# Attention stage: from 3 score banks, 3 banks of transposed tiles and 2 output banks to 4, 3 and 1, with transposes 5 tiles behind

## The chip, the cores and the metric

One core of a Trainium2 chip runs the whole program. The metric is the device time of one execution in microseconds (us). The engines are TensorE (PE in the profile, with its weight loads as PEld), VectorE (DVE), ScalarE (ACT), GpSimd (POOL) and the DMA queues that SyncE (SP) issues.

## The reference, cut to what matters

The program is two layers over x of 8 x 512 x 128. The part that the change touches is the attention of the second layer, 16 heads of 8, with scores multiplied by a decay mask per head ahead of the softmax:

```python
q = proj(Wq, bq); k = proj(Wk, bk); v = proj(Wv, bv)        # (B, H, S, D) = (8, 16, 512, 8)
attn_scores = jnp.einsum('bhqd,bhkd->bhqk', q, k) / jnp.sqrt(jnp.float32(D))
...
attn_scores = attn_scores * decay_mask[None]
attn_probs = jax.nn.softmax(attn_scores, axis=-1)
out = jnp.einsum('bhqk,bhkd->bhqd', attn_probs, v)
out = out.transpose(0, 2, 1, 3).reshape(B, S, H * D)
return jnp.einsum('bse,fe->bsf', out, Wo) + bo
```

## The kernel before

The attention is the last stage, from about 642 us to the end. It is cut into 512 units (`LAST`), 64 for each of the 8 batches: a unit is one head and one tile of 128 queries against all 512 keys. The order of work is written out by hand: every engine runs a loop over n, and does in iteration n the things listed here.

- TensorE: the score matmul of unit n (L1803) into one of the score banks; in two of eight iterations half of a group's value passes (L1765); then four 128x128 transposes (L1822) of the exponentials of unit n - BACK into one of three banks, `bank_of`.
- VectorE: the mask pass (L1866), which multiplies the scores by the mask, writes them to `sm` and reduces them to the row maximum `mx`; in every second iteration the copy (L1874) of the transposed tiles of unit n - BACK, where that is odd, to `pT` (a part of `y_all`).
- GpSimd: the negated maximum `nmx` (L1898).
- ScalarE: in every second iteration the same copy for even units (L1835), ahead of the exponential of unit n (L1853), which writes `pr`.

`sm`, `mx` and `nmx` are rings of 4. A group is 8 units (4 heads, 2 query tiles), 64 groups in all. Its value passes multiply the padded values by the group's transposed tiles. They are 16 matmuls in the program, which the profile records as 32, each on 32 columns of the array (`32 * j`). Groups 0 to 3 of a batch gather in bank 6, groups 4 to 7 in bank 7. ScalarE copies each of these (L1848, `pv`), TensorE turns it into rows (L1776), VectorE divides by the sums (L1879, L1884); once a batch TensorE turns the result back (L1784), ScalarE copies it (L1841), TensorE projects it (L1792) and VectorE adds it to x (L1889). These insertions are the table `EXTRA`, at the units `SUM_AT`, `BACK_AT` and `OUT_AT`; they take banks of the same ring as the transposed tiles. `wait_read` holds TensorE until the bank used three uses ago has been read.

The waits that the prediction speaks of are TensorE's: for the score bank to be free, for the exponentials that it transposes, for the copies of all eight tiles of a group ahead of its value passes, and for the output bank to be copied out:

```python
if n >= 3:
    pe.wait_ge(D["mx_ok"], n - 2)
...
pe.wait_ge(D["pr_ok"], k + 1)
...
pe.wait_ge(D["by_dve"], 4 * group + 4)
...
if q in (0, 4) and b:
    pe.wait_ge(D["pv_ok"], 2 * b - 1 + q // 4)
```

Of the kernel before, what the change touches and what calls it, by code (L numbers as in the profile page):

```python
# [24 lines left out]
ACT = mybir.ActivationFunctionType  # L25
AX = mybir.AxisListType.X

P = 128
NB, S, DM = 8, 512, 128
# [138 lines left out]
def two_layers_kernel(nc, ins, out):  # L168
    ctx = ExitStack()
    with ctx:  # L170
# [26 lines left out]
        ident = sb("ident", [P, P])  # L197
# [87 lines left out]
        with ExitStack() as work:  # L285
            wb = in_scope(work)
# [990 lines left out]
        AHEAD = 8  # L1277
# [398 lines left out]
        with ExitStack() as work:  # L1676
            wb = in_scope(work)
            LAST = NB * AH * NT
            LATE = 28
            BACK = 3  # L1680
            GROUPS = LAST // 8
            PV_AT = (13, 17)
            SUM_AT = (44, 64 + 12)
            BACK_AT = 64 + 16
            OUT_AT = 64 + 22
            sm = wb("sm", [P, 4, S])
            pr = wb("pr", [P, 4, S])
            mx = wb("mx", [P, 4])
            nmx = wb("nmx", [P, 4])
            pv = wb("pv", [P, 2, S])  # L1690
# [20 lines left out]
            def extra_before(k):  # L1711

                return sum(at <= k for at, _, _ in EXTRA)

            def bank_of(k):

                return banks[3 + (k + extra_before(k)) % 3]

            def bank_of_extra(x):

                return banks[3 + (EXTRA[x][0] + x) % 3]

            def moved_out(m):

# [15 lines left out]
            @block.tensor  # L1740
            def _(pe):
                def wait_read(use):

                    for x, (at, what, i) in enumerate(EXTRA):
                        if at + x == use:
                            pe.wait_ge(D[{"rows": "att_ok", "back": "aT_ok", "out": "x_ok"}[what]], i + 1)
                            return
                    for m in range(max(0, use - len(EXTRA)), min(use + 1, LAST)):
                        if m + extra_before(m) == use:
                            pe.wait_ge(D["by_dve"] if m % 2 else D["by_act"], m // 2 + 1)  # L1750

                def weighted(group, part):

                    b, q = divmod(group, 8)
                    hh, half = q // 2, q % 2
                    if part == 0:
                        pe.wait_ge(D["by_act"], 4 * group + 4)
                        pe.wait_ge(D["by_dve"], 4 * group + 4)
                        if q == 0:
                            pe.wait_ge(vp_ok, b + 1)  # L1760
                        if q in (0, 4) and b:
                            pe.wait_ge(D["pv_ok"], 2 * b - 1 + q // 4)
                    for kt in (2 * part, 2 * part + 1):
                        for j in range(4):
                            i = pe.matmul(banks[6 + hh // 2][32 * j:32 * j + 32, half * 256:half * 256 + 256],  # L1765
                                          vpad[:, b % 2, kt, 4 * j + hh], pT[:, group % 2, j, kt],
                                          start=(kt == 0 and q in (0, 4)), stop=True, skip_group_check=True)
                    if part:
                        i.then_inc(D["pv_ps"], 1)

                def as_rows(x, i):

                    wait_read(EXTRA[x][0] + x - 3)
                    pe.wait_ge(D["pv_ok"], i + 1)
                    for t in range(NT):
                        ins_ = pe.transpose(bank_of_extra(x)[:, t * P:(t + 1) * P], pv[:, i % 2, t * P:(t + 1) * P], ident[:])  # L1776
                    ins_.then_inc(D["rows_ps"], 1)

                def turned_back(x, b):

                    wait_read(EXTRA[x][0] + x - 3)
                    pe.wait_ge(D["att_ok"], 2 * b + 2)
                    for t in range(NT):
                        i = pe.transpose(bank_of_extra(x)[:, t * P:(t + 1) * P], att[:, t], ident[:])  # L1784
                    i.then_inc(D["back_ps"], 1)

                def projected(x, b):

                    wait_read(EXTRA[x][0] + x - 3)
                    pe.wait_ge(D["aT_ok"], b + 1)  # L1790
                    for t in range(NT):
                        i = pe.matmul(bank_of_extra(x)[:, t * P:(t + 1) * P], aT[:, t * P:(t + 1) * P], w_att[:], start=True,  # L1792
                                      stop=True)
                    i.then_inc(D["y_ps"], 1)

                for n in range(LAST + LATE):
                    if n < LAST:
                        s, qt, h = unit(n)
                        if qt == 0 and s % 4 == 0:
                            pe.wait_ge(qk_in[s % AHEAD // 4], 128 * (s // AHEAD) + 128)  # L1800
                        if n >= 3:
                            pe.wait_ge(D["mx_ok"], n - 2)
                        pe.matmul(banks[n % 3], qx[:, s % AHEAD, qt * P:(qt + 1) * P], kx[:, s % AHEAD], start=True,  # L1803
                                  stop=True).then_inc(D["s_ps"], 1)
                    for part, at in enumerate(PV_AT):
                        if n % 8 == at % 8 and 0 <= (n - at) // 8 < GROUPS:
                            weighted((n - at) // 8, part)
                    k = n - BACK
                    for x, (at, what, i) in enumerate(EXTRA):
                        if at == k and what == "rows":  # L1810
                            as_rows(x, i)
                        if at == k and what == "back":
                            turned_back(x, i)
                        if at == k and what == "out":
                            projected(x, i)
                    if 0 <= k < LAST:
                        use = k + extra_before(k)
                        if use >= 3:
                            wait_read(use - 3)
                        pe.wait_ge(D["pr_ok"], k + 1)  # L1820
                        for kt in range(NT):
                            i = pe.transpose(bank_of(k)[:, kt * P:(kt + 1) * P], pr[:, k % 4, kt * P:(kt + 1) * P], ident[:])  # L1822
                        i.then_inc(D["t_ps"], 1)

            @block.scalar
            def _(act):
                nc.scalar.preload_act_table(ACT.Exp)
                for n in range(LAST + LATE):
                    m = n - BACK
                    if 0 <= m < LAST and m % 2 == 0:  # L1830
                        act.wait_ge(D["t_ps"], m + 1)
                        if m >= 16:
                            act.wait_ge(D["pv_ps"], m // 8 - 1)
                        into, of = moved_out(m)
                        nc.scalar.copy(into, of).then_inc(D["by_act"], 1)  # L1835
                    for x, (at, what, i) in enumerate(EXTRA):
                        if what == "back" and n == at + BACK:
                            act.wait_ge(D["back_ps"], i + 1)
                            if i:
                                act.wait_ge(D["y_ps"], i)  # L1840
                            nc.scalar.copy(turned_tiles(aT[:]), bank_of_extra(x).rearrange("p (t c) -> p t c", t=NT)).then_inc(D["aT_ok"], 1)  # L1841
                    for jj, at in enumerate(SUM_AT):
                        b, rest = divmod(n - at + 1, 64)
                        if rest == 0 and 0 <= b < NB:
                            act.wait_ge(D["pv_ps"], 8 * b + 4 * jj + 4)
                            if b:
                                act.wait_ge(D["rows_ps"], 2 * b - 1 + jj)
                            nc.scalar.copy(pv[:, jj], banks[6 + jj]).then_inc(D["pv_ok"], 1)  # L1848
                    if n < LAST:
                        act.wait_ge(D["sm_ok"], n + 1)  # L1850
                        if n >= 4:
                            act.wait_ge(D["t_ps"], n - 3)
                        nc.scalar.activation(pr[:, n % 4], sm[:, n % 4], ACT.Exp,  # L1853
                                             bias=nmx[:, n % 4:n % 4 + 1]).then_inc(D["pr_ok"], 1)

            @block.vector
            def _(dve):
                for n in range(LAST + LATE):
                    if n < LAST:
                        s, qt, h = unit(n)  # L1860
                        dve.wait_ge(D["s_ps"], n + 1)
                        if n >= 4:
                            dve.wait_ge(D["pr_ok"], n - 3)
                        dve.sem_inc(gap, 1)
                        first = (NT - 1 - qt) * P
                        nc.vector.tensor_tensor_reduce(sm[:, n % 4], banks[n % 3], mask[:, h, first:first + S], 1.0, -3e38,  # L1866
                                                       ALU.mult, ALU.max, mx[:, n % 4:n % 4 + 1]).then_inc(D["mx_ok"], 1)
                    m = n - BACK
                    if 0 <= m < LAST and m % 2:
# [77 lines left out]
```

## Time and profile before

| | us |
|---|---|
| median of 3 runs | 1180.88 (1180.35 to 1182.16) |
| the profiled execution | 1181.02 |
| its span, first to last instruction | 1179.3 |
| one batch of the attention, steady state | 65.57 |
| TensorE / VectorE / ScalarE busy in that batch | 64.70 / 61.58 / 60.29 |

The span lacks 1.7 us of the execution's time. Busy time of TensorE includes matmuls that wait in the array behind others, so 64.70 of 65.57 does not say that it had no free time; the starts of its instructions do. Of the 40 slices of the page one is 29.5 us, and the attention fills the last 18.

### The profile page before, as it was taken

The page shows a single profiled execution, that of the slowest core. Times are in us where ns is not written, and L with a number is a line of the kernel's source. Part 1 is how long each engine was busy: PE and PEld are TensorE (multiplying, and loading weights), DVE is VectorE, ACT ScalarE, POOL GpSimd, SP SyncE. Part 2 cuts the span into 40 slices and gives each one's busy share as a digit, 9 for nine tenths or more (in the row PEclk, how much of TensorE's full clock was granted, in tenths as well). Part 3 has the DMA queues.
Part 4 walks back from the last instruction along what each step waited for, and adds up shares of the span by engine and source line. Part 5 has one row for each costly group of instructions (what it writes and reads, how often), then busy time and mean ns, then how long its engine had stood idle before and what let it go on. Part 6 is the DMA issues. An engine that isn't in the chain of part 4 may idle for free. (4 is left out here: it accounts for less than half of the span.)

```text
span 1179.3 us, 27398 instructions
## 1 busy us (share of the span) xinstructions
PE 1060.3 (90%) x8135; PEld 737.4 (63%) x8143; DVE 981.7 (83%) x3363; ACT 761.6 (65%) x1537; POOL 296.0 (25%) x757
## 2 busy tenths in 40 slices
PE   6999999969999946777767999999999999999997
PEld 4787777759766634454434666666666666666664
DVE  6777777759777656888987999999999999999996
ACT  3444444413455534445434999999999999999995
POOL 2444444540000044322400221222222222212211
PEclk9999999979999977899988999999999999999999
DMA  6411111110222212342332011111111111111110
GB/s 185 140 46 46 46 48 49 51 46 11 59 82 77 83 47 87 106 127 86 98 120 69 29 36 41 50 39 43 35 49 42 42 37 34 51 42 45 34 45 11
DMA packets 79668, 71.14 MB, mean 60 GB/s; under 512 B 11897, under 2 KB 73234, under 8 KB 79522
## 3 DMA queue, kind: packets, MB, share of 16 engines
q1 hardware_dynamic: 75026, 59.92, 16.6%
q0 software_dynamic: 4496, 9.45, 2.7%
q8 instruction: 70, 1.15, 0.4%
q14 instruction: 76, 0.62, 0.2%
HBM read 42.47 MB, written 26.87 MB: 59 GB/s over the span
## 5 line engine op out<-in xcount | busy, mean ns | idle before, releaser
L1853 ACT ACTIVATE pr<-sm,nmx 128x512 f32<-128x512 f32 x512 | 355.7, 721 | 36.8 <-POOL nmx L1898 32.0
L1866 DVE CUSTOM_DVE_ANT_0 sm<-bank,mask 128x512 f32<-128x512 f32 x512 | 341.2, 685 | 31.9 <-PE bank L1803 20.9
L1822 PE MATMUL bank<-ident,pr 128*128 128x128 f32 x2048 | 319.5, 278 | 9.8 <-ACT pr L1853 5.1
L1822 PEld LDWEIGHTS bank<-ident,pr 128*128 128x128 f32 x2048 | 235.2, 141 | 119.8 <-issue 86.6
L1898 POOL TENSOR_SCALAR nmx<-mx 128x1 f32<-128x1 f32 x512 | 106.6, 208 | 473.2 <-DVE mx L1866 400.2
L1803 PE MATMUL bank<-kx,qx 72*128 72x512 bf16 x512 | 195.6, 383 | 3.5 <-PEq L1307 3.0
L1874 DVE COPY y_all<-bank 128x512 f32<-128x512 f32 x256 | 175.7, 686 | 1.6 <-PE bank L1822 1.6
L1835 ACT COPY y_all<-bank 128x512 f32<-128x512 f32 x256 | 146.3, 571 | 6.8 <-PE bank L1822 5.7
L1765 PE MATMUL bank<-y_all,vpad 128*32 128x256 f32 x2048 | 136.8, 385 | 0.9 <-DVE y_all L1874 0.9
L1379 POOL DMA_INDIRECT ffn<-ys_d,slots x64 | 61.3, 958 | 248.2 <-POOLq L1000 160.0
L1430 PE MATMUL bank<-ew,x2T 128*128 128x512 f32 x128 | 71.4, 698 | 31.9 <-DVEq L1637 31.9
L1765 PEld LDWEIGHTS bank<-y_all,vpad 128*32 128x32 f32 x2048 | 53.8, 109 | 63.1 <-issue 41.1
L1161 ACT ACTIVATE sg<-bank 128x256 f32<-128x256 f32 x104 | 39.9, 383 | 70.0 <-PE bank L1097 36.1
L427 POOL DMA_INDIRECT xs_d<-xn_all,slots x64 | 67.6, 1057 | 47.8 <-DVE slots L776 30.7
L1634 DVE SCALAR_TENSOR_TENSOR x<-bank,gw,x 128x128 f32<-128x128 f32 x256 | 69.0, 342 | 6.1 <-PE bank L1430 5.5
L1097 PE MATMUL bank<-w,xT_s 128*128 x144 | 73.9, 595 | 0.0
L1430 PEld LDWEIGHTS bank<-ew,x2T 128*128 128x128 f32 x128 | 26.0, 215 | 66.0 <-DVEq L1637 38.6
L1176 DVE COPY xT_s<-bank 128x128 f32<-128x128 f32 x104 | 30.1, 290 | 40.9 <-PE bank L1081 40.7
L1803 PEld LDWEIGHTS bank<-kx,qx 72*128 72x128 bf16 x512 | 49.9, 98 | 4.9 <-issue 3.8
L1121 PEld LDWEIGHTS bank<-w,eoT 128*128 128x128 f32 x288 | 38.0, 192 | 22.0 <-issue 21.9
L1256 DVE TENSOR_TENSOR eo<-sg,bank 128x256 f32<-128x256 f32 x104 | 43.6, 419 | 3.2 <-ACT sg L1161 2.1
L1121 PE MATMUL bank<-w,eoT 128*128 x288 | 44.3, 277 | 1.1 <-ACT eoT L1153 1.1
(293 smaller groups left out, 1648.2 us busy)
## 6 DMA issues: line engine op xcount, KB each, us to landing
qx<-q_d SPq DMA_DIRECT2D x128, 72.0 KB
kx<-k_d SPq DMA_DIRECT2D x128, 72.0 KB
mask<-mirror_d SPq DMA_DIRECT2D x16, 448.0 KB, 5.0
q_d<-parts SPq DMA_DIRECT2D x40, 128.0 KB
xr<-xs_d SPq DMA_DIRECT2D x72, 64.0 KB, 1.8
ys_d<-yo SPq DMA_DIRECT2D x72, 64.0 KB, 1.7
xs_rows_d<-xs SPq DMA_DIRECT2D x8, 512.0 KB, 2.6
k_d<-parts SPq DMA_DIRECT2D x24, 128.0 KB
```

Source lines behind the costliest of these rows:

```text
L1097: ins_ = pe.matmul(banks[k % 3], xT_s[:, k % 4], w13[:, bass.ds(slot[k], 1)].rearrange("p a m h -> p (a m h)"), start=True, stop=True)
L1121: ins_ = pe.matmul(banks[4 + k % 2][:, 0:DM], by[:, k % 3, m * P:(m + 1) * P], w, start=(m == 0), stop=(m == 1))
L1430: i = pe.matmul(banks[2 * (t % 2) + j][:], x2T[:, t * P:(t + 1) * P], ew[:, 4 * j:4 * j + 4].rearrange("p e o -> p (e o)"), start=True, st ...
L1634: i = own2.did(nc.vector.scalar_tensor_tensor(xt, banks[2 * j + e // 4][:, (e % 4) * P:(e % 4 + 1) * P], gw[:, t, e:e + 1], xt, ALU.mult, ...
L1765: i = pe.matmul(banks[6 + hh // 2][32 * j:32 * j + 32, half * 256:half * 256 + 256], vpad[:, b % 2, kt, 4 * j + hh], pT[:, group % 2, j, k ...
L1803: pe.matmul(banks[n % 3], qx[:, s % AHEAD, qt * P:(qt + 1) * P], kx[:, s % AHEAD], start=True, stop=True).then_inc(D["s_ps"], 1)
L1822: i = pe.transpose(bank_of(k)[:, kt * P:(kt + 1) * P], pr[:, k % 4, kt * P:(kt + 1) * P], ident[:])
L1835: nc.scalar.copy(into, of).then_inc(D["by_act"], 1)
L1853: nc.scalar.activation(pr[:, n % 4], sm[:, n % 4], ACT.Exp, bias=nmx[:, n % 4:n % 4 + 1]).then_inc(D["pr_ok"], 1)
L1866: nc.vector.tensor_tensor_reduce(sm[:, n % 4], banks[n % 3], mask[:, h, first:first + S], 1.0, -3e38, ALU.mult, ALU.max, mx[:, n % 4:n % 4 ...
L1874: nc.vector.tensor_copy(into, of).then_inc(D["by_dve"], 1)
L1898: nc.gpsimd.tensor_scalar(nmx[:, n % 4:n % 4 + 1], mx[:, n % 4:n % 4 + 1], -1.0, None, ALU.mult).then_inc(D["sm_ok"], 1)
```

## The change

Five things, in the attention alone. The score matmul rotates over banks 0 to 3 in place of 0 to 2, and so waits for the mask pass of unit n - 4 in place of n - 3. `BACK` is 5 in place of 3, so the transposes and their copies come two iterations later, and `pr` is a ring of 7 (`HELD`) in place of 4. The three banks of transposed tiles move up by one. All eight groups of a batch gather in bank 7 alone. Both halves of a group's value passes stand in one iteration, n = 8 * group + 15, in place of 13 and 17. The insertions move by two iterations with the rest.

```diff
-            LATE = 28
-            BACK = 3
+            LATE = 30
+            BACK = 5
+            HELD = BACK + 2
-            PV_AT = (13, 17)
-            SUM_AT = (44, 64 + 12)
-            BACK_AT = 64 + 16
-            OUT_AT = 64 + 22
+            PV_AT = (15, 15)
+            SUM_AT = (46, 64 + 14)
+            BACK_AT = 64 + 18
+            OUT_AT = 64 + 24
-            pr = wb("pr", [P, 4, S])
+            pr = wb("pr", [P, HELD, S])
...
-                return banks[3 + (k + extra_before(k)) % 3]
+                return banks[4 + (k + extra_before(k)) % 3]
...
-                        if q in (0, 4) and b:
-                            pe.wait_ge(D["pv_ok"], 2 * b - 1 + q // 4)
+                        if q in (0, 4) and group:
+                            pe.wait_ge(D["pv_ok"], 2 * b + q // 4)
...
-                            i = pe.matmul(banks[6 + hh // 2][32 * j:32 * j + 32, half * 256:half * 256 + 256],
+                            i = pe.matmul(banks[7][32 * j:32 * j + 32, half * 256:half * 256 + 256],
...
-                        if n >= 3:
-                            pe.wait_ge(D["mx_ok"], n - 2)
-                        pe.matmul(banks[n % 3], qx[:, s % AHEAD, qt * P:(qt + 1) * P], kx[:, s % AHEAD], start=True,
+                        if n >= 4:
+                            pe.wait_ge(D["mx_ok"], n - 3)
+                        pe.matmul(banks[n % 4], qx[:, s % AHEAD, qt * P:(qt + 1) * P], kx[:, s % AHEAD], start=True,
...
-                            nc.scalar.copy(pv[:, jj], banks[6 + jj]).then_inc(D["pv_ok"], 1)
+                            nc.scalar.copy(pv[:, jj], banks[7]).then_inc(D["pv_ok"], 1)
...
-                        if n >= 4:
-                            act.wait_ge(D["t_ps"], n - 3)
-                        nc.scalar.activation(pr[:, n % 4], sm[:, n % 4], ACT.Exp,
+                        if n >= HELD:
+                            act.wait_ge(D["t_ps"], n - HELD + 1)
+                        nc.scalar.activation(pr[:, n % HELD], sm[:, n % 4], ACT.Exp,
```

On TensorE before, where group 4 of the second batch begins its value passes. L1822 are transposes (one waiting and three behind it), L1803 scores, L1765 value passes, L1776 the turning of `pv` into rows:

```order
L1822 MATMUL bank<-ident,pr 128x128 [waits d_pr_ok,d_by_dve]
L1822 MATMUL bank<-ident,pr 128x128 x3
L1803 MATMUL bank<-kx,qx 128x512 [waits d_mx_ok]
L1822 MATMUL bank<-ident,pr 128x128 [waits d_pr_ok,d_by_act]
L1822 MATMUL bank<-ident,pr 128x128 x3
L1803 MATMUL bank<-kx,qx 128x512 [waits d_mx_ok]
L1765 MATMUL bank<-y_all,vpad 32x256 [waits d_pv_ok,d_by_dve,d_by_act]
L1765 MATMUL bank<-y_all,vpad 32x256 x7
L1822 MATMUL bank<-ident,pr 128x128 [waits d_pr_ok,d_by_dve]
L1822 MATMUL bank<-ident,pr 128x128 x3
L1803 MATMUL bank<-kx,qx 128x512 [waits d_mx_ok]
L1822 MATMUL bank<-ident,pr 128x128 [waits d_pr_ok,d_by_act]
```

The same place after (L1823, L1804 and L1766 are these lines, one further down):

```order
L1823 MATMUL bank<-ident,pr 128x128 [waits d_pr_ok,d_by_act]
L1823 MATMUL bank<-ident,pr 128x128 x3
L1804 MATMUL bank<-kx,qx 128x512 [waits d_mx_ok]
L1766 MATMUL bank<-y_all,vpad 32x256 [waits d_pv_ok,d_by_dve,d_by_act]
L1766 MATMUL bank<-y_all,vpad 32x256 x15
L1823 MATMUL bank<-ident,pr 128x128 [waits d_pr_ok,d_by_dve]
L1823 MATMUL bank<-ident,pr 128x128 x3
L1804 MATMUL bank<-kx,qx 128x512 [waits d_mx_ok,qk_in1]
L1823 MATMUL bank<-ident,pr 128x128 [waits d_pr_ok,d_by_act]
L1823 MATMUL bank<-ident,pr 128x128 x3
L1804 MATMUL bank<-kx,qx 128x512 [waits d_mx_ok]
```

The eight value passes and the eight that came four scores later now stand together behind one score. Their first waits for the same semaphores, but `d_pv_ok` now stands for the copy of groups 0 to 3 of the same batch, and not for one that ran half a batch earlier.

On ScalarE after, around that copy (L1849 is `pv`, L1836 the copy of transposed tiles, L1854 the exponential); it is in iteration 109, and the value passes above are in iteration 111:

```order
L1854 ACTIVATE pr<-sm,nmx 128x512 [waits d_t_ps,d_sm_ok] x2
L1836 COPY y_all<-bank 128x4x128 [waits d_pv_ps,d_t_ps]
L1854 ACTIVATE pr<-sm,nmx 128x512 [waits d_t_ps,d_sm_ok] x2
L1836 COPY y_all<-bank 128x4x128 [waits d_pv_ps,d_t_ps]
L1849 COPY pv<-bank 128x512 [waits d_rows_ps,d_pv_ps]
L1854 ACTIVATE pr<-sm,nmx 128x512 [waits d_t_ps,d_sm_ok] x2
```

The copy of `pv` keeps its place behind a copy of transposed tiles and ahead of two exponentials; what has moved against it is TensorE's waiting block, two iterations later, where before the next user of the bank came half a batch later.

## Rows read from the trace of the kernel before

**Rows 1.** The page: engines over the span, and TensorE's granted clock in tenths.

```profile
PE 1060.3 (90%) x8135; PEld 737.4 (63%) x8143; DVE 981.7 (83%) x3363; ACT 761.6 (65%) x1537; POOL 296.0 (25%) x757
...
PEclk9999999979999977899988999999999999999999
```

**Rows 2.** Busy time by stretch: one batch of the attention.

```profile
863.36:928.93 65.57, 64.70 (x598) 42.58 (x597) 61.58 (x166) 60.29 (x100) 14.26 (x69) 1.00 0.13 42
```

**Rows 3.** The chain that ended last, in order of time: start, us, what.

```profile
863.36 1.09 PE bank L1792 x8
867.12 1.00 PE bank L1765 x16
...
875.05 1.00 PE bank L1765 x16
...
928.93 1.09 PE bank L1792 x8
```

**Rows 4.** Timeline of TensorE: start, us, line, operation, count.

```profile
935.95 0.63 PE L1822 MATMUL bank<-ident,pr 128*128 128x128 f32 x4
936.41 0.38 PE L1803 MATMUL bank<-kx,qx 72*128 72x512 bf16 x1
936.72 1.07 PE L1765 MATMUL bank<-y_all,vpad 128*32 128x256 f32 x16
937.72 0.66 PE L1822 MATMUL bank<-ident,pr 128*128 128x128 f32 x4
938.21 0.38 PE L1803 MATMUL bank<-kx,qx 72*128 72x512 bf16 x1
938.43 0.60 PE L1822 MATMUL bank<-ident,pr 128*128 128x128 f32 x4
938.87 0.38 PE L1803 MATMUL bank<-kx,qx 72*128 72x512 bf16 x1
```

**Rows 5.** Timeline of VectorE over the same stretch.

```profile
936.54 0.68 DVE L1866 CUSTOM_DVE_ANT_0 sm<-bank,mask 128x512 f32<-128x512 f32 x1
...
937.15 0.69 DVE L1874 COPY y_all<-bank 128x512 f32<-128x512 f32 x1
937.75 0.68 DVE L1866 CUSTOM_DVE_ANT_0 sm<-bank,mask 128x512 f32<-128x512 f32 x1
...
938.82 0.69 DVE L1866 CUSTOM_DVE_ANT_0 sm<-bank,mask 128x512 f32<-128x512 f32 x1 [0.38 <-PE bank L1803]
```

**Rows 6.** Timeline of ScalarE over the same stretch.

```profile
935.08 1.52 ACT L1853 ACTIVATE pr<-sm,nmx 128x512 f32<-128x512 f32 x2
936.50 0.56 ACT L1835 COPY y_all<-bank 128x512 f32<-128x512 f32 x1
937.08 1.33 ACT L1853 ACTIVATE pr<-sm,nmx 128x512 f32<-128x512 f32 x2
938.41 0.58 ACT L1835 COPY y_all<-bank 128x512 f32<-128x512 f32 x1
...
939.97 0.72 ACT L1853 ACTIVATE pr<-sm,nmx 128x512 f32<-128x512 f32 x1 [0.35 <-POOL nmx L1898]
```

**Rows 7.** Timeline of the end, where the last value passes stand together.

```profile
1168.34 0.69 DVE L1874 COPY y_all<-bank 128x512 f32<-128x512 f32 x1 [1.56 <-PE bank L1822]
...
1169.17 1.93 PE L1765 MATMUL bank<-y_all,vpad 128*32 128x256 f32 x32 [0.88 <-DVE y_all L1874]
```

**Rows 8.** The copies of the output banks, all of them: least, median, greatest ns.

```profile
L1848 ACT COPY pv<-bank x16: 584/587/590, 686.2 to 1171.2; 128x512 f32<-128x512 f32 x16
```

**Rows 9.** Timeline of VectorE around a reciprocal and a division.

```profile
984.33 0.68 DVE L1866 CUSTOM_DVE_ANT_0 sm<-bank,mask 128x512 f32<-128x512 f32 x1
...
985.67 0.68 DVE L1866 CUSTOM_DVE_ANT_0 sm<-bank,mask 128x512 f32<-128x512 f32 x1
```

**Rows 10.** Timeline of TensorE around a projection.

```profile
994.61 1.16 PE L1792 MATMUL bank<-w_att,aT 128*128 128x128 f32 x8
995.60 0.60 PE L1822 MATMUL bank<-ident,pr 128*128 128x128 f32 x4
```

More of the change, by code:

```diff
@@ L1715, in bank_of @@
             def bank_of(k):
-                return banks[3 + (k + extra_before(k)) % 3]
+                return banks[4 + (k + extra_before(k)) % 3]
             def bank_of_extra(x):
-                return banks[3 + (EXTRA[x][0] + x) % 3]
+                return banks[4 + (EXTRA[x][0] + x) % 3]
             def moved_out(m):
@@ L1821, in _ @@
                         for kt in range(NT):
-                            i = pe.transpose(bank_of(k)[:, kt * P:(kt + 1) * P], pr[:, k % 4, kt * P:(kt + 1) * P], ident[:])
+                            i = pe.transpose(bank_of(k)[:, kt * P:(kt + 1) * P], pr[:, k % HELD, kt * P:(kt + 1) * P], ident[:])
                         i.then_inc(D["t_ps"], 1)
@@ L1865, in _ @@
                         first = (NT - 1 - qt) * P
-                        nc.vector.tensor_tensor_reduce(sm[:, n % 4], banks[n % 3], mask[:, h, first:first + S], 1.0, -3e38,
+                        nc.vector.tensor_tensor_reduce(sm[:, n % 4], banks[n % 4], mask[:, h, first:first + S], 1.0, -3e38,
                                                        ALU.mult, ALU.max, mx[:, n % 4:n % 4 + 1]).then_inc(D["mx_ok"], 1)
```

## The prediction

> **What bounds the kernel now.** I read the page first [rows 1]: TensorE is busiest, and its clock is at the upper of its two levels (2.4 GHz) in all of the attention. The stretch of one batch comes next [rows 2]: 64.70, 61.58 and 60.29 us of 65.57 busy on TensorE, VectorE and ScalarE. Three engines share the load almost evenly, so what counts is how they wait for each other. The chain of waits gives the rhythm: from one block of value passes to the next but one 7.93 us (867.12 to 875.05) [rows 3]. I call that a period; it is 8 units. A batch is 8 periods, 63.44 us, and 2.13 for its insertions (rows, turning back, projection).
>
> The timelines show what the engines could do alone. TensorE: score to next score 0.66, score to block 0.31, block of half a group to transposes 1.00, transposes to score 0.49 behind a block, else 0.44 [rows 4]. So 6 x 0.66 + 2 x 1.80 = 7.56 a period. VectorE: 12 operations at 0.607 from start to start [rows 5] = 7.28. ScalarE: exponential to exponential 0.61, exponential to copy 0.62, copy to exponential 0.58 [rows 6], four of each, 7.24. None explains 7.93. Two waits do. VectorE starts a mask pass at 938.82, 0.61 after the score's start at 938.21, having stood idle 0.38: the block held the score back [rows 4, 5]. And TensorE's transposes start at 935.95, not at the regular distance, but 0.15 after the first of two exponentials (935.08 plus 0.72) ended [rows 4, 6]: it waits for exponential n - 3.
>
> **The change, step by step.** *Joining the halves.* The last 32 recorded value matmuls run together in 1.93 us [rows 7]; as a half takes 1.07 and hands over after 1.00 [rows 4], a whole hands over after 1.86. TensorE alone then needs 1.86 + 0.49 + 7 x 0.66 + 0.31 = 7.28 a period, 0.28 less. *BACK = 5 and the ring of 7* take TensorE's wait for the exponential off the path. *The fourth score bank* lets TensorE be a score further ahead. All three engines would then need about 7.28.
>
> *What this meets.* Call the iteration of the block N. The block waits for VectorE's copy of the group's last tile. That is unit N - 8, which VectorE copies in its iteration N - 3, behind the mask pass of N - 3; before it was the same distance (unit 8g + 7, copied in 8g + 10, block at 8g + 13). From there VectorE has three mask passes and one copy ahead of it, 4 x 0.607 = 2.43 us. But the next score now reaches it 0.14 + 1.86 + 0.49 + 0.61 = 3.10 after the copy ends; with the half block 2.24. VectorE starves 0.7 us a period whatever TensorE's lead. Walking once around, from the block's start at 0: transposes 1.86, score N + 1 at 2.35, its mask pass 2.96; then, 0.607 apart, copy, pass, pass, copy, pass, pass, and the copy of the next group's last tile at 7.21; it ends at 7.90 (0.69, [rows 5]), and the next block starts 0.14 later, as in [rows 7] (1169.03 to 1169.17): **8.04**. The other way around gives nearly the same: ScalarE's exponential starts 1.15 after its mask pass (938.82 to 939.97 [rows 5, 6]) and its copy 0.69 after the transposes (937.72 to 938.41 [rows 4, 6]); its copies in iterations N + 2 and N + 4 end at 5.3 and 7.1, and TensorE, needing these banks back for its transposes in N + 5 and N + 7 (three banks, still three), sends score N + 8 at 7.7 and could begin the block at 8.0. Taken 8.04: 62 periods from unit 15 to 511 x (8.04 - 7.93) = **+6.8 us**. Bounds: 7.9 to 8.2 (each hand-over 0.04 shorter or longer), -2 to +17 us.
>
> *One output bank.* The first block of groups 4 and 0 must now wait until ScalarE has copied bank 7, in iteration N - 2. Before, its next user came half a batch later. In the walk the exponential of N - 3 starts at 6.60 + 1.15 = 7.75 on ScalarE; then come a copy of tiles (8.37), the copy of the bank (8.9, lasting 0.59 [rows 8]), and the block at 9.6 in place of 8.04: 1.57 later. Behind it on TensorE stand the transposes of N - 5 and score N + 1, for which VectorE already starves, and ScalarE's copy of N - 5; so it adds fully. Fifteen times (all groups 0 and 4 but the first): **+23.6 us**. Bounds: nothing if the block comes 1.57 late for another reason; 2.2 each, 33 us, if an exponential is queued first.
>
> The Trainium skill, page "Perfetto Trace Analysis", section "Matmuls", wants independent matmul groups to rotate through different banks so that the evacuation of one overlaps the matmuls of the next. Read as the bare evacuation, it would charge each of the fifteen with the copy and its hand-over, 0.59 + 0.14, 11 us in all, and a total of 1206 in place of the one below. The row for the copy agrees with the 0.59; my higher figure comes from what is queued ahead of it on ScalarE.
>
> *Insertions.* The rows: a reciprocal and a division put 1.34 in place of 0.61 between two mask passes [rows 9], +0.73 on VectorE, in the walk ahead of the last copy; and the transposes two uses later want the bank back as soon as the division ends, which makes it 0.95, twice a batch. Turning back (0.44, like any four transposes) now stands right behind a block, in the same period as the projection, 0.99 [rows 10], with a copy of 0.59 on ScalarE; walked through, 1.35. Together 15 x 0.95 + 7 x 1.35 = 23.7 against 7.5 x 2.13 = 16.0 before: **+7.7 us** (bounds 0 to 12).
>
> *Costing nothing:* the ring of 7 (exponential n waits for transposes n - 7, two iterations behind TensorE), GpSimd's negations (its wait is for the mask pass, and its ring of 4 as before), the loads of q and k on SyncE's queue (released by scores, which come no earlier than one unit). Start and end: the first block comes some 1.4 us earlier, but the last copies run 1.4 us longer behind the last score; taken as zero.
>
> Sum: 6.8 + 23.6 + 7.7 = 38.1 on the profiled execution's 1181.0, which is the runs' median (1180.9) within 0.2: **1219 us**, 3.2% slower.
>
> **Rivals.** *A, the output bank is free in time:* ScalarE runs far enough ahead, or the blocks lie later than walked, so that the 1.57 vanish; 1219 - 24 = 1195. For it: ScalarE has 0.8 us of idle time a period. Against: the copy of the bank stands behind an exponential that can't start before 7.75. *B, faster:* the period falls to the engines' own 7.3, as TensorE's lead of four scores covers the block. Then 62 x (7.30 - 7.93) = -39, and with 31 for bank and insertions 1173. It decides at 7.42. For it: TensorE's removed waits and 0.28 of its own. Against: the wait for the copy in iteration N - 3, which no lead can pass. *C, no change:* the period comes out near 7.42, since VectorE's starving is partly made good by operations that the walk puts too late; 1181. *D, the clock:* TensorE waits about 2 us in one piece fifteen times, and its clock falls to the lower level (1.2 GHz), as it did in the slices before the attention where it was less busy [rows 1]. If the 2.35 us from block to score then double, 15 x 2.35 = 35 more, 1254. Against: in steady state no such pause exists to show it.
>
> **How the numbers follow.** The forecast has 0.66, A 0.14, B 0.09, C 0.05, D 0.06. The forecast's own range, with its bounds mostly not all at one end, is 1204 to 1234. With A, the range is 1190 to 1234, leaving 0.2 outside. A measurement here can tell about 0.2% from no change. Faster 0.09, same 0.05, slower 0.86.
>
> **What would show it.** The profile after should have blocks of 32 recorded matmuls every 8.0 us, VectorE idle some 0.7 us a period, ended by scores, and one block in four starting 1.5 us late behind ScalarE's copy of `pv`. The transposes should no longer wait for exponentials. The prediction is wrong in sign if the period is under 7.42; A holds if no block waits for that copy.

## The result: slower by 3.9%

| | before | after |
|---|---|---|
| median of the runs, us | 1181.52 (4 runs) | 1228.17 (4 runs) |
| ratio after to before | | 1.0386 (95% interval 1.0373 to 1.0399) |
| span of the profiled execution, us | 1179.3 | 1226.3 |
| mean granted clock of TensorE | 0.958 | 0.941 |

The forecast was 1219 (1190 to 1234), so 38 us more; 47 came. The page of the changed kernel answers to [rows 1]: TensorE is busy 22 us longer for the same matmuls, 13 of them in the attention, and VectorE, with the same work, has a smaller share of a longer span. All 47.0 us lie in the attention: from 640 us to the end are 586.3 us in place of 539.3.

```profile
PE 1082.1 (88%) x8143; PEld 763.6 (62%) x8143; DVE 976.7 (80%) x3363; ACT 762.1 (62%) x1537; POOL 296.1 (24%) x757
...
PEclk9989989889999958989899999999999999999999
```

One batch, the answer to [rows 2], takes 72.01 in place of 65.57 us. The column behind GpSimd's is the granted clock: 0.98, where the batch before had 1.00.

```profile
859.71:931.72 72.01, 66.44 (x597) 45.11 (x597) 60.93 (x166) 60.25 (x99) 14.25 (x68) 0.98 0.12 39
```

The chain in order of time answers to [rows 3]: one row for each block of value passes, with its start and how long it holds the chain.

```profile
843.69 1.86 PE bank L1766 x32
...
851.68 1.92 PE bank L1766 x32
...
859.73 1.92 PE bank L1766 x32
...
869.29 1.93 PE bank L1766 x32
...
878.29 1.86 PE bank L1766 x32
```

From 851.68 to 859.73 are 8.05 us, the period; from 859.73 to 869.29 are 9.56, a block that comes 1.5 late; from there to the next, 9.00 with the insertion of the rows (8.93 by the first matmuls). Now TensorE around such a late block; behind an operation stands how long the engine was idle and what ended it.

```profile
830.65 0.66 PE L1823 MATMUL bank<-ident,pr 128*128 128x128 f32 x4 [0.18 <-ACT y_all L1836]
831.15 0.38 PE L1804 MATMUL bank<-kx,qx 72*128 72x512 bf16 x1
833.05 3.42 PE L1766 MATMUL bank<-y_all,vpad 128*32 128x256 f32 x32 [1.52 <-ACT pv L1849]
836.41 0.80 PE L1823 MATMUL bank<-ident,pr 128*128 128x128 f32 x4
837.04 0.38 PE L1804 MATMUL bank<-kx,qx 72*128 72x512 bf16 x1
```

ScalarE at the same time: a copy of tiles, the copy of the output bank, two exponentials, and then nothing until the transposes behind the block.

```profile
831.86 0.57 ACT L1836 COPY y_all<-bank 128x512 f32<-128x512 f32 x1
832.32 0.59 ACT L1849 COPY pv<-bank 128x512 f32<-128x512 f32 x1
832.80 1.34 ACT L1854 ACTIVATE pr<-sm,nmx 128x512 f32<-128x512 f32 x2
837.24 0.59 ACT L1836 COPY y_all<-bank 128x512 f32<-128x512 f32 x1 [3.10 <-PE bank L1823]
```

The block before it is a usual one. The transposes ahead of it wait for ScalarE's copy of tiles, and it comes 0.37 behind its score, where 0.31 is regular:

```profile
822.61 0.66 PE L1823 MATMUL bank<-ident,pr 128*128 128x128 f32 x4 [0.17 <-ACT y_all L1836]
823.10 0.38 PE L1804 MATMUL bank<-kx,qx 72*128 72x512 bf16 x1
823.47 1.93 PE L1766 MATMUL bank<-y_all,vpad 128*32 128x256 f32 x32
```

VectorE around this block, and behind the late one. Its copy ends at 823.32, and the block starts 0.15 later:

```profile
822.64 0.68 DVE L1875 COPY y_all<-bank 128x512 f32<-128x512 f32 x1
...
825.06 0.68 DVE L1867 CUSTOM_DVE_ANT_0 sm<-bank,mask 128x512 f32<-128x512 f32 x1
...
826.43 0.69 DVE L1867 CUSTOM_DVE_ANT_0 sm<-bank,mask 128x512 f32<-128x512 f32 x1 [0.68 <-PE bank L1804]
...
837.64 0.69 DVE L1867 CUSTOM_DVE_ANT_0 sm<-bank,mask 128x512 f32<-128x512 f32 x1 [3.85 <-PE bank L1804]
```

The block at 833.05 took 3.42 us, where the others take 1.93. The clock by stretches of 2 us (stretch, length, TensorE busy, granted clock) says why:

```profile
831.20:833.20 2.00, 0.48 (x7) 1.00 0.01 5
833.20:835.20 2.00, 2.00 (x24) 0.53 0.15 53
835.20:837.20 2.00, 2.00 (x17) 0.61 0.19 65
837.20:839.20 2.00, 2.00 (x17) 1.00 0.21 68
```

TensorE had stood idle for 1.5 us. Then it ran at the lower of its two levels (1.2 GHz) for most of the block, and into the transposes behind it, and from 837 us on at the upper (2.4 GHz) again. Seven of the fifteen late blocks went so: 3.0 to 3.6 us each, and the block after them came 10.56 us later in place of 8.93.

### The profile page after: what moved, and what is told of

The parts are those of the page before. It is cut to its first block and busy times, and to the rows that moved or that the text cites. A ratio compares the mean times of both kernels' runs of the same rounds, so it can differ in the third digit from the quotient of the medians.

```text
span 1226.3 us, 27403 instructions
## 1 busy us (share of the span) xinstructions
PE 1082.1 (88%) x8143; PEld 763.6 (62%) x8143; DVE 976.7 (80%) x3363; ACT 762.1 (62%) x1537; POOL 296.1 (24%) x757
## 5 line engine op out<-in xcount | busy, mean ns | idle before, releaser
L1867 DVE CUSTOM_DVE_ANT_0 sm<-bank,mask 128x512 f32<-128x512 f32 x512 | 337.2, 684 | 85.1 <-PE bank L1804 84.5
L1854 ACT ACTIVATE pr<-sm,nmx 128x512 f32<-128x512 f32 x512 | 351.6, 719 | 36.7 <-POOL nmx L1899 34.7
L1823 PE MATMUL bank<-ident,pr 128*128 128x128 f32 x2048 | 322.9, 280 | 20.7 <-ACT y_all L1836 11.8
L1823 PEld LDWEIGHTS bank<-ident,pr 128*128 128x128 f32 x2048 | 238.7, 142 | 131.7 <-ACT y_all L1836 47.1
L1804 PE MATMUL bank<-kx,qx 72*128 72x512 bf16 x512 | 196.4, 386 | 3.0 <-PEq L1307 3.0
L1836 ACT COPY y_all<-bank 128x512 f32<-128x512 f32 x256 | 146.5, 572 | 53.4 <-PE bank L1823 53.2
L1766 PE MATMUL bank<-y_all,vpad 128*32 128x256 f32 x2048 | 133.5, 404 | 23.5 <-ACT pv L1849 21.2
L1766 PEld LDWEIGHTS bank<-y_all,vpad 128*32 128x32 f32 x2048 | 70.8, 114 | 75.4 <-ACT y_all L1836 29.1
L1804 PEld LDWEIGHTS bank<-kx,qx 72*128 72x128 bf16 x512 | 50.2, 98 | 5.4 <-issue 4.3
```

The source lines that it names most:

```text
L1766: i = pe.matmul(banks[7][32 * j:32 * j + 32, half * 256:half * 256 + 256], vpad[:, b % 2, kt, 4 * j + hh], pT[:, group % 2, j, kt], start= ...
L1804: pe.matmul(banks[n % 4], qx[:, s % AHEAD, qt * P:(qt + 1) * P], kx[:, s % AHEAD], start=True, stop=True).then_inc(D["s_ps"], 1)
L1854: nc.scalar.activation(pr[:, n % HELD], sm[:, n % 4], ACT.Exp, bias=nmx[:, n % 4:n % 4 + 1]).then_inc(D["pr_ok"], 1)
L1867: nc.vector.tensor_tensor_reduce(sm[:, n % 4], banks[n % 4], mask[:, h, first:first + S], 1.0, -3e38, ALU.mult, ALU.max, mx[:, n % 4:n % 4 ...
```

## The experiments

All ratios are against the kernel before, run on the same chip. "Period" is the usual distance from one group's block to the next group's, read from the timelines.

**e1, the copy of the output bank two iterations earlier.**

```diff
-            SUM_AT = (46, 64 + 14)
+            SUM_AT = (44, 64 + 12)
```

> Computes the same. The changed kernel with ScalarE's copy of the output bank two iterations earlier (SUM_AT 44 and 76): ahead of the exponential of N - 4 and not of N - 2. Theory 1 (the 1.54 us by which every fourth block of value passes came late is the wait for that copy, and the stretch of low clock behind seven of them comes from the pause): the delayed blocks go from 9.58 to about 8.1 us behind the block before, 15 x 1.5 = 23 us, and the blocks at the lower clock (3.4 in place of 1.9 us) vanish, some 11 us more: 1194. Rival (the block is late because ScalarE as a whole is late there, so that its copies of tiles end as late without the output bank): under 8 us less, 1220. Second rival (the clock falls for another reason): 1205, with slow blocks still there.

1191.94 us, ratio 1.0080 (1.0063 to 1.0097). The period stays 8.05, no block waits for the copy, none is slow, and the granted clock is 1.00 from 700 to 1150 us. The block of group 4 of the third batch and the one before it:

```profile
813.93 1.93 PE L1766 MATMUL bank<-y_all,vpad 128*32 128x256 f32 x32
...
821.94 1.93 PE L1766 MATMUL bank<-y_all,vpad 128*32 128x256 f32 x32
```

The late block was late for that one copy. Of the 36 us that went, some 24 are the wait (9.58 to 8.00, fifteen times), 11 the low clock, and 2 the rows: they moved along with the copy, and the block behind them comes 8.77 in place of 8.93 later.

**e2, two output banks and three score banks again.** BACK = 5 and the joined block stay.

```diff
-                return banks[4 + (k + extra_before(k)) % 3]
+                return banks[3 + (k + extra_before(k)) % 3]
...
-                            i = pe.matmul(banks[7][32 * j:32 * j + 32, half * 256:half * 256 + 256],
+                            i = pe.matmul(banks[6 + hh // 2][32 * j:32 * j + 32, half * 256:half * 256 + 256],
...
-                        if n >= 4:
-                            pe.wait_ge(D["mx_ok"], n - 3)
-                        pe.matmul(banks[n % 4], qx[:, s % AHEAD, qt * P:(qt + 1) * P], kx[:, s % AHEAD], start=True,
+                        if n >= 3:
+                            pe.wait_ge(D["mx_ok"], n - 2)
+                        pe.matmul(banks[n % 3], qx[:, s % AHEAD, qt * P:(qt + 1) * P], kx[:, s % AHEAD], start=True,
...
```

> Computes the same. The changed kernel with the banks of before: 3 score banks, 3 of transposed tiles, 2 output banks; BACK = 5 and the joined block stay. Theory 1: the fourth score bank is worth nothing here, since the block waits for VectorE's copy of iteration N - 3, and VectorE has 2.43 us of work left against 3.1; the period stays 8.04, no block waits for the output bank, no low clock: 1194, as with the early copy. Rival (the fourth bank carries some of the load): period 8.3 or more, 16 us on top, 1210 or more.

1192.97 us, ratio 1.0086 (1.0065 to 1.0106). Three blocks of it on TensorE:

```profile
940.17 1.93 PE L1766 MATMUL bank<-y_all,vpad 128*32 128x256 f32 x32
...
948.22 1.93 PE L1766 MATMUL bank<-y_all,vpad 128*32 128x256 f32 x32
...
956.22 1.93 PE L1766 MATMUL bank<-y_all,vpad 128*32 128x256 f32 x32
```

8.05 and 8.00, as with four score banks in e1. Beside the joined block the fourth score bank buys nothing: this kernel without it equals e1 with it within their intervals, and the rows, which e1 moved too, make some 2 us in its favour.

**e3, the block two iterations later.**

```diff
-            PV_AT = (15, 15)
+            PV_AT = (17, 17)
```

> Computes the same. The changed kernel with the joined block two iterations later (PV_AT 17, 17), so that the copy it waits for is in VectorE's iteration N - 5, and ScalarE's copy of the output bank (left at the same unit) in N - 4. Theory 1: VectorE no longer starves by 0.7 us a period, which falls from 8.04 towards the engines' own 7.28, say 7.5: 62 x 0.54 = 33 us less, with the wait for the bank and the low clock gone as well (34): 1160, faster than before. Rival (TensorE's block of 1.86 us is too long to hide behind four score banks, wherever it stands): period 7.9 or more, 1185 or more.

1192.30 us, ratio 1.0085 (1.0068 to 1.0102). Theory 1 missed here by 32 us: the period is 7.99, not 7.5. TensorE ahead of a block now:

```profile
905.56 0.66 PE L1823 MATMUL bank<-ident,pr 128*128 128x128 f32 x4 [0.18 <-ACT y_all L1836]
906.05 0.38 PE L1804 MATMUL bank<-kx,qx 72*128 72x512 bf16 x1
906.36 1.93 PE L1766 MATMUL bank<-y_all,vpad 128*32 128x256 f32 x32
```

The block follows its score at the regular 0.31, so it waits for nothing; but the transposes ahead wait for ScalarE's copy of tiles to give back one of the three banks. That is the other way around the loop, which the prediction's walk had put at 8.0. Two loops of nearly equal length hold the period, and moving the block undoes only one, for 0.06 us a period. The late block of groups 0 and 4 is gone as well, and with it the low clock, which is where most of these 36 us come from, as in e1.

**e4, halves again.** The rest as changed.

```diff
-            PV_AT = (15, 15)
+            PV_AT = (15, 19)
```

> Computes the same. The changed kernel with the value passes in two halves again (PV_AT 15, 19), the rest as changed. Theory 1 (the joining, with the copy in N - 3, sets 8.04): the next score reaches VectorE 2.24 us after the copy, inside its 2.43, so the period falls to TensorE's own 7.56, 62 x 0.48 = 30 us less; the wait for the output bank remains, a little under 1.5 us fifteen times, with low clock behind some: about 1198. Rival (the joining is neutral and the period comes from the banks of tiles or from BACK): period 7.9 or more, 1220 or more.

1180.91 us, ratio 0.9990 (0.9980 to 1.0001): the speed of before, where I expected 1198. The period is 7.55, as expected. What my 1198 still held is the low clock: the wait for the output bank is there fifteen times (1.23 to 1.26 us idle), but no half block behind it is slow.

```profile
906.60 1.07 PE L1766 MATMUL bank<-y_all,vpad 128*32 128x256 f32 x16
...
910.38 1.07 PE L1766 MATMUL bank<-y_all,vpad 128*32 128x256 f32 x16
...
913.84 0.38 PE L1804 MATMUL bank<-kx,qx 72*128 72x512 bf16 x1
915.45 1.07 PE L1766 MATMUL bank<-y_all,vpad 128*32 128x256 f32 x16 [1.23 <-ACT pv L1849]
916.46 0.66 PE L1823 MATMUL bank<-ident,pr 128*128 128x128 f32 x4
```

1228 - 30 for the period - 11 for the clock - 4 for shorter waits are 1183.

**e5, BACK = 5 alone.** The kernel before with the transposes 5 tiles behind; halves, three score banks and two output banks as before.

```diff
-            LATE = 28
-            BACK = 3
+            LATE = 30
+            BACK = 5
+            HELD = BACK + 2
-            PV_AT = (13, 17)
-            SUM_AT = (44, 64 + 12)
-            BACK_AT = 64 + 16
-            OUT_AT = 64 + 22
+            PV_AT = (15, 19)
+            SUM_AT = (46, 64 + 14)
+            BACK_AT = 64 + 18
+            OUT_AT = 64 + 24
-            pr = wb("pr", [P, 4, S])
+            pr = wb("pr", [P, HELD, S])
...
```

> Computes the same. The kernel before with the transposes 5 tiles behind alone (BACK = 5, the ring of 7, halves at 15 and 19, insertions two iterations later): 3 score banks, 3 of tiles, 2 output banks. Theory (the halves with BACK = 5 run at TensorE's own 7.55 a period, as in the run with halves, where it was measured with a fourth score bank): period 7.55 against 7.93 of before, no wait for the output bank, which cost the run with halves 15 x 1.3: 1181 - 19 = 1162, the fastest yet. Rival (the fourth score bank is what lets it run at 7.55): period 7.8, 1175 or more.

1161.84 us, ratio 0.9831 (0.9816 to 0.9846). It beats both kernels. From 800 to 900 us TensorE is busy 99.71 us of 100, and by its starts it hardly waits: the half blocks come 3.78 apart.

```profile
895.30 1.00 PE bank L1766 x16
899.08 1.00 PE bank L1766 x16
902.85 1.00 PE bank L1766 x16
906.63 1.00 PE bank L1766 x16
```

Twice 3.78 is 7.56, which is what [rows 4] gave as TensorE's own need. So the ring of `pr` and the two iterations of distance are the good part of the change, worth 19 us, and they need no fourth score bank.

**e6, four banks of tiles.** e3 with 3 score banks, 4 banks of tiles and 1 output bank.

```diff
-                return banks[4 + (k + extra_before(k)) % 3]
+                return banks[3 + (k + extra_before(k)) % 4]
...
-                        pe.matmul(banks[n % 4], qx[:, s % AHEAD, qt * P:(qt + 1) * P], kx[:, s % AHEAD], start=True,
+                        pe.matmul(banks[n % 3], qx[:, s % AHEAD, qt * P:(qt + 1) * P], kx[:, s % AHEAD], start=True,
...
-                        if use >= 3:
-                            wait_read(use - 3)
+                        if use >= 4:
+                            wait_read(use - 4)
...
```

> Computes the same. The run with the late block (period 7.99), with the banks as 3 of scores, 4 of tiles and 1 output bank. Theory (with the block moved, TensorE waits for ScalarE's copies of tiles, since it needs a bank back after three units, and this holds 7.99): with four banks of tiles the period falls, to about 7.7, where VectorE's short lead over three score banks holds it: 62 x 0.29 = 18 us less than 1192, 1174. Rival (the 1.86 us block itself holds the period at 8.0): 1190 or more.

1170.94 us, ratio 0.9907 (0.9892 to 0.9922). The periods are 7.72 and 7.80 by turns.

```profile
866.98 1.94 PE L1766 MATMUL bank<-y_all,vpad 128*32 128x256 f32 x32
...
874.70 1.93 PE L1766 MATMUL bank<-y_all,vpad 128*32 128x256 f32 x32
...
882.50 1.93 PE L1766 MATMUL bank<-y_all,vpad 128*32 128x256 f32 x32
```

The 7.99 of e3 did come from the three banks of tiles, since one score bank less can only add a wait. The waits of the new bound, on the score banks (waited for, in us, times, longest):

```profile
PEld bank L1804 <- DVE mx L1867: 16.6, 49, 0.6
```

**e7, the joined block alone.** The kernel before with `PV_AT` changed.

```diff
-            PV_AT = (13, 17)
+            PV_AT = (15, 15)
```

> Computes the same. The kernel before with the value passes joined alone (PV_AT 15, 15; BACK = 3; 3, 3 and 2 banks). The copy that the block waits for is then in VectorE's iteration N - 5. Theory (the transposes behind the block wait for the exponential of n - 3, and VectorE starves behind the block): period 8.2 or more, 1195 to 1215. Rival (only the copy in N - 3 makes joining dear): period 7.9 or less, 1180 or less.

1239.63 us, ratio 1.0485 (1.0465 to 1.0505): dearer than I expected, with a period of 8.78.

```profile
922.83 1.93 PE L1765 MATMUL bank<-y_all,vpad 128*32 128x256 f32 x32
...
931.61 1.93 PE L1765 MATMUL bank<-y_all,vpad 128*32 128x256 f32 x32
```

TensorE's wait for exponentials, which over the same stretch (700 to 1150 us) took 2.8 us in the kernel before:

```profile
PE bank L1822 <- ACT pr L1853: 43.6, 125, 0.7
```

Joining the halves costs 58 us by itself. It is the edit that harms most, and BACK = 5 takes back 47 of the 58 (e2 is the same with it).

**e8, the banks alone.** The kernel before with 4, 3 and 1 banks.

```diff
-                            i = pe.matmul(banks[6 + hh // 2][32 * j:32 * j + 32, half * 256:half * 256 + 256],
+                            i = pe.matmul(banks[7][32 * j:32 * j + 32, half * 256:half * 256 + 256],
...
-                        pe.matmul(banks[n % 3], qx[:, s % AHEAD, qt * P:(qt + 1) * P], kx[:, s % AHEAD], start=True,
+                        pe.matmul(banks[n % 4], qx[:, s % AHEAD, qt * P:(qt + 1) * P], kx[:, s % AHEAD], start=True,
```

> Computes the same. The kernel before with the banks alone changed: 4 of scores, 3 of tiles, 1 output bank; BACK = 3, halves at 13 and 17. Theory: the fourth score bank gives nothing, since TensorE waits for exponentials; the first half block of groups 0 and 4 waits for ScalarE's copy two iterations back, but TensorE, held back by the exponentials, is less far ahead: some 0.8 us fifteen times, 1193. Rival (the fourth score bank gives as much as the output bank takes): 1181 or less.

1198.48 us, ratio 1.0148 (1.0132 to 1.0163). The first half blocks of groups 0 and 4 come 5.08 behind the one before (one of them 5.37). In the kernel before the same fifteen came 3.82 to 4.26 behind, so the wait adds 0.8 to 1.3 us each, 17 in all, which is the whole difference. The fourth score bank gives nothing here either. One of the fifteen:

```profile
856.31 1.07 PE L1765 MATMUL bank<-y_all,vpad 128*32 128x256 f32 x16 [0.85 <-ACT pv L1848]
```

**e9 and e10, the copy of the output bank one iteration later and one earlier.**

```diff
-            SUM_AT = (46, 64 + 14)
+            SUM_AT = (47, 64 + 15)
```

> Computes the same. The changed kernel with ScalarE's copy of the output bank one iteration later (SUM_AT 47 and 79), behind one more exponential. Theory (the wait of the block is the queue on ScalarE ahead of that copy, and the low clock follows the pause): the pause grows from 1.54 to some 2.2 us, 15 x 0.7 = 10 us, and all fifteen blocks run at the lower clock in place of seven, 8 x 1.63 = 13 us: 1251. Rival (the seven slow blocks have nothing to do with the length of the pause): as many as before, 1238.

1252.84 us, ratio 1.0609 (1.0584 to 1.0634). The late block is now 10.30 behind the one before in place of 9.58, a pause of 2.2 us:

```profile
842.11 1.93 PE L1766 MATMUL bank<-y_all,vpad 128*32 128x256 f32 x32 [2.24 <-ACT pv L1849]
```

The time is the theory's by luck, not by its terms. This very block kept the upper level of the clock; 11 of 15 are slow, not all. And the period behind it, with the rows moved too, is 9.48 in place of 8.93. It makes 15 x 0.72 = 10.8 for the pause, 15 x 0.55 = 8.3 for the rows, which the theory lacked, and 7.2 for the low clock (18.6 behind eleven blocks in place of 11.4 behind seven), where the theory had 13. The spans of the two profiled executions differ by 26.7.

```diff
-            SUM_AT = (46, 64 + 14)
+            SUM_AT = (45, 64 + 13)
```

> Computes the same. The changed kernel with that copy one iteration earlier (SUM_AT 45 and 77), ahead of the exponential of N - 3. Theory: the copy ends one exponential (0.62) and one copy of tiles (0.57) earlier on ScalarE, a pause of 0.4 us in place of 1.54, fifteen times 1.1 = 17 us less, and no low clock, 11 us less: 1228 - 28 = 1200. Rival (the pause goes in full, as with two iterations): 1192.

1199.51 us, ratio 1.0163 (1.0138 to 1.0187), between e1 and the changed kernel, with no slow block. The same block here:

```profile
822.50 1.93 PE L1766 MATMUL bank<-y_all,vpad 128*32 128x256 f32 x32 [0.42 <-ACT pv L1849]
```

Each place in ScalarE's queue has its price.

**e11, the changed kernel again.**

> The changed kernel itself, a second profile. If the low clock behind the pauses is a matter of the pause alone, the same seven or so blocks of value passes out of fifteen take 3.0 to 3.6 us in place of 1.93; if it is chance, another number of them does, in other batches. The time moves by 1.6 us for each.

1226.18 us in one run. The same seven blocks were slow, at the same places of the program (in both profiles that of group 4 of the third batch takes 3.4 us, and that of group 0 of the next 1.93). So it is hardly chance, yet the pause alone, 1.4 to 1.5 us in all fifteen, does not decide it. Nor does more pause always bring the low clock: two of these seven blocks (group 4 of the third and of the seventh batch) are not among the eleven of e9.

## Why the prediction was right, and where it was not

**The period.** The walk gave 8.04 us for the joined block; it is 8.05. Its sign was not plain from the busy times, which all speak for a gain. The transposes no longer wait for exponentials, as forecast: the profile has no such wait of TensorE's matmuls. The walk's first way around stands in the rows: the block waits for VectorE's copy three iterations back, by 0.06 us, and with 1.86 us of block ahead of the next score, VectorE runs dry. The idle time of 0.68 us at 826.43 is the 0.7 that was forecast. That joining is the cause is shown by e4 (halves: 7.55). But the one distance, on which the prediction put the weight, does not hold the period alone: without it (e3) the period is 7.99, still above the 7.93 of before, and it takes the fourth bank of tiles as well (e6) to bring it down to 7.76 on average. The walk had this second way around as nearly the same. No run undoes the second way alone. 62 x (8.05 - 7.93) = 7.4 us, forecast 6.8.

**The output bank.** Forecast 1.57 us late, measured 1.54 (9.58 - 8.04), 15 times: 23.1, forecast 23.6. e1, e9 and e10 move it as the queue on ScalarE says. The rule that independent groups should rotate through banks (the Trainium skill, "Perfetto Trace Analysis", section "Matmuls") is borne out here: e5 with two output banks is 19 us faster than e4 with one, at the same period. Read as bare evacuation it would have given 11 us.

**The insertions.** Rows 0.89 a time (forecast 0.95), turning back and projection 1.16 together (1.35): 15 x 0.89 + 7 x 1.16 - 16.0 = 5.5 us, forecast 7.7.

**The clock.** This term was missing from the sum: the other three came to 36.0 where 38.1 were forecast, and the clock made it 47. That 1228 still lies in the range is owed to the width that the bounds of the other terms gave it. The clock stood as rival D: fifteen times 2.35 us at a chance of 0.06. In fact the clock fell behind seven of fifteen pauses, 1.63 us each, 11.4 us. The step that failed is the one that set it aside with "in steady state no such pause exists to show it": a lack of such a pause in the trace of before said nothing for or against. That it comes with the pauses is shown (e1, e10: no long pause, no slow block; e9: longer pauses, more slow blocks). Behind the 1.2 us pauses of e4 it did not fall; there only half a block follows, and whether the shorter pause or the shorter block spared it was not tried. Why seven and not fifteen is open.

The four make 7.4 + 23.1 + 5.5 + 11.4 = 47.4; the spans differ by 47.0.

**The rivals.** A (the bank is free in time) fell: fourteen waits for the copy stand in the profile, 21 us; the profile puts the fifteenth, 1.4 us, down to a copy of VectorE's. B and C (a period of 7.42 or less) fell at 8.05. The step on the fourth score bank, "lets TensorE be a score further ahead", got no price of its own in the sum; e2 shows that it has none beside the joined block, and e8 that it has none in the kernel before.

## What to carry to other kernels

When three engines are equally busy, walk once around the loop of waits with starts from the timeline before joining work into larger blocks: a block is only hidden if what the next engine has left is longer than the block with the work and hand-overs up to that engine's next input (here 2.43 us against 3.10). Where two loops come out equal, moving one wait gives next to nothing. A single accumulation bank has the price of the queue ahead of its copy, not of the copy alone; try the copy at two or three places, and try each part of such a change alone: here one of them was worth 1.7%.

## What the runs showed of the hardware

TensorE's granted clock fell to its lower level in seven of fifteen blocks behind an idle time of 1.4 to 1.5 us (the changed kernel), in 11 of 15 behind one of 2.0 to 2.2 (e9), and in none behind 1.2 to 1.3 (e4, half blocks) or 0.3 to 0.4 (e10). Each fall of the changed kernel cost 1.63 us. In two profiles it fell at the same seven places of the program; in e9 two of these seven kept the upper level. What decides between the places is open.
